# Key blocks kept in the ring across two query groups, first weights in smaller pieces, GpSimd's first loads held back, in an attention and FFN layer on 8 cores

## The diff under test

Three things change.

Key blocks: `scores(1)` reads key blocks 0 and 1 from the buffers in which `scores(0)` left them, and `scores(2)` reads blocks 1, 2 and 3 from where they were for groups 0 and 1; its order of blocks becomes 1, 2, 3, 0, 4, 5. So five 2 MB loads of KR are no longer made. Blocks 0 and 1 also keep their RB. In SyncE's program the second query block (QBo) now follows right behind the load of key block 1 and its RB; before it there was one more key block load. The loads of XR0 for `px(0)`, of the third query block and of RB are issued at other places.

First weights: the 1 MB load of chunks 0 and 1 of Wk becomes two of 512 KB, and so does that of chunks 0 to 3 of Wq; the casts are split the same way, and chunk 0 of the first product waits for the first halves only.

GpSimd: its casting loads are not issued before the first piece of Wq has landed.

Beside these, two semaphores of VectorE (`s_skb`, `s_bq`) are replaced by its general counter.

```diff
--- before.py
+++ after.py
@@ -24,9 +24,14 @@
 NKB = [2, 4, 6, 8]
 
 
+S_ORDER = [[0, 1], [0, 1, 2, 3], [1, 2, 3, 0, 4, 5], list(range(8))]
+
+HELD = {(1, 0): (0, 0), (1, 1): (0, 1), (2, 1): (0, 1), (2, 2): (1, 2), (2, 3): (1, 3)}
+
+
 def s_units(g):
 
-    return [(s, t) for s in range(2 * g + 2) for t in range(4) if s <= (4 * g + t) // 2]
+    return [(s, t) for s in S_ORDER[g] for t in range(4) if s <= (4 * g + t) // 2]
 
 
 S_BASE = [sum(len(s_units(h)) for h in range(g)) for g in range(5)]
@@ -68,15 +73,21 @@
 
 
 PX_BANK = [6, 7, 0, 1]
+
+
+def slab_done(g, s):
+
+    return S_BASE[g] + 1 + max(x for x, (q, t) in enumerate(s_units(g)) if q == s)
 
 
 def ring_uses():
     uses = []
     for g, kind in ((0, 'S'), (1, 'S'), (2, 'S'), (1, 'X'), (3, 'S'), (2, 'X'), (3, 'X')):
         if kind == 'S':
-            for s in range(2 * g + 2):
-                done = S_BASE[g] + len([1 for (q, t) in s_units(g) if q <= s])
-                uses.append((kind, g, s, done))
+            for s in S_ORDER[g]:
+                if (g, s) not in HELD:
+                    last = max([g] + [h for (h, q), first in HELD.items() if first == (g, s)])
+                    uses.append((kind, g, s, slab_done(last, s)))
         else:
             for h in range(8):
                 uses.append((kind, g, h, 16 * g + 2 * h + 2))
@@ -85,8 +96,13 @@
 
 USES = ring_uses()
 USE_IX = {(k, g, i): n for n, (k, g, i, d) in enumerate(USES)}
-RB_IX = {(g, i): n for n, (k, g, i, d) in enumerate([u for u in USES if u[0] == 'S'])}
-RB_DONE = [d for (k, g, i, d) in USES if k == 'S']
+for _now, (_g, _s) in HELD.items():
+    USE_IX[('S',) + _now] = USE_IX[('S', _g, _s)]
+
+RB_SEQ = [(g, s) for g in range(4) for s in S_ORDER[g] if (g, s) not in ((1, 0), (1, 1))]
+RB_IX = {gs: m for m, gs in enumerate(RB_SEQ)}
+RB_IX[1, 0], RB_IX[1, 1] = RB_IX[0, 0], RB_IX[0, 1]
+RB_DONE = [slab_done(1 if m < 2 else g, s) for m, (g, s) in enumerate(RB_SEQ)]
 
 
 ITEMS = [('nat', t) for t in range(16)]
@@ -243,7 +259,7 @@
         s_id, s_idb, s_cst = sem("ident_loaded"), sem("identb_loaded"), sem("consts_set")
         s_w0, s_w1, s_wq, s_fl = sems("w0_loaded", 4), sems("wk1_loaded", 2), sems("wq_loaded", 8), sems("fk_loaded", 4)
         s_w0b = sems("w0_second_loaded", 4)
-        s_h0, s_c0d, s_c0a = sems("first_weights_loaded", 4), sem("first_cast_by_vector"), sem("first_cast_by_scalar")
+        s_h0, s_c0d, s_c0a = sems("first_weights_loaded", 6), sem("first_cast_by_vector"), sem("first_cast_by_scalar")
         s_m, s_me = sem("m_units"), sem("m_evicted")
         s_ld = sems("ring_item_loaded", 4)
         s_p1, s_sum, s_sq, s_am, s_sd, s_mm, s_r, s_xn = sem("act_sums"), sem("row_means"), sem("squares_done"), sem("abs_max_done"), sem("sd_done"), sem("square_max_done"), sem("row_scales_done"), sem("xn_done")
@@ -254,7 +270,7 @@
         s_bc, s_xm, s_xc, s_nx = sem("mu_a_spread"), sem("xt_centred"), sem("xc_done"), sem("nx_done")
         s_nxst, s_xcs = sems("nxT_stored", 2), sems("xcT_stored", 2)
         s_q, s_qe, s_qst = sem("q_units"), sem("q_evicted"), sems("q_stored", 2)
-        s_skb, s_fb, s_bq = sem("skb_done"), sem("bias_loaded"), sem("bias_quantized")
+        s_fb = sem("bias_loaded")
         s_nkl, s_nxl = sems("nk_loaded", 12), sems("nxb_loaded", 4)
         s_f, s_u, s_ry, s_ny, s_nyst = sem("ffn_units"), sem("u_evicted"), sem("ry_done"), sem("ny_done"), sems("ny_stored", 4)
         s_mob, s_muo, s_xo, s_xos = sem("other_mu_spread"), sem("muo_copied"), sem("xco_done"), sems("xco_stored", 2)
@@ -308,10 +324,12 @@
                     if c == 0:
                         p.wait_ge(s_c0a, 1)
                         p.wait_ge(s_c0d, 1)
+                    elif c == 1:
+                        p.wait_ge(s_c0a, 2)
                     elif c == 2:
-                        p.wait_ge(s_c0d, 2)
+                        p.wait_ge(s_c0d, 3)
                     elif c == 4:
-                        p.wait_ge(s_c0d, 3)
+                        p.wait_ge(s_c0d, 4)
                         p.wait_ge(s_w0[1], 16)
                     elif c % 4 == 0:
                         p.wait_ge(s_w0[c // 4], 32)
@@ -571,10 +589,13 @@
                         a.wait_ge(s_nkst[z % 2], 16 * (z // 2))
                     a.activation(NKS[z % 2], x.rearrange("p (f c) -> p c f", c=16), AF.Copy).then_inc(s_nk, 1)
 
-                a.dma_start(out=RG[1], in_=wq0[:, 0:4, :].rearrange("p c e -> p (c e)")).then_inc(s_h0[1], 16)
+                for c in range(2):
+                    a.dma_start(out=RG[1][:, 1024 * c:1024 * c + 1024],
+                                in_=wq0[:, 2 * c:2 * c + 2, :].rearrange("p c e -> p (c e)")).then_inc(s_h0[1 + 4 * c], 16)
                 a.dma_start(out=RG[3], in_=wk[0][:, 4:6, :].rearrange("p c e -> p (c e)")).then_inc(s_h0[3], 16)
-                a.wait_ge(s_h0[0], 16)
-                a.activation(WK[:, 0, 0:2, :].rearrange("p c e -> p (c e)"), RG[0], AF.Copy).then_inc(s_c0a, 1)
+                for c in range(2):
+                    a.wait_ge(s_h0[4 * c], 16)
+                    a.activation(WK[:, 0, c, :], RG[0][:, 1024 * c:1024 * c + 1024], AF.Copy).then_inc(s_c0a, 1)
                 a.wait_ge(s_cst, 3)
                 for u in range(64):
                     m_evict(u)
@@ -769,7 +790,7 @@
                     row = bank(7)[:, 128:256].rearrange("p (f o) -> p f o", o=1).to_broadcast([128, 128, 16])
                     if z == 0:
                         v.wait_ge(s_m, 64)
-                    v.reciprocal(SKB[:, 128 * z:128 * z + 128], bank(7)[:, 128:256]).then_inc(s_skb, 1)
+                    v.reciprocal(SKB[:, 128 * z:128 * z + 128], bank(7)[:, 128:256]).then_inc(s_dv, one())
                     if z < 11:
                         v.tensor_tensor(x, x, row, op=ALU.mult).then_inc(s_kq, 1)
                     else:
@@ -801,8 +822,10 @@
                 v.memset(EPS, 1e-5).then_inc(s_cst, 1)
                 v.memset(CMAG, MAGIC).then_inc(s_cst, 1)
                 v.memset(CNMAG, -MAGIC).then_inc(s_cst, 1)
-                v.wait_ge(s_h0[1], 16)
-                v.tensor_copy(WQ0[:, 0:4, :].rearrange("p c e -> p (c e)"), RG[1]).then_inc(s_c0d, 1)
+                for c in range(2):
+                    v.wait_ge(s_h0[1 + 4 * c], 16)
+                    v.tensor_copy(WQ0[:, 2 * c:2 * c + 2, :].rearrange("p c e -> p (c e)"),
+                                  RG[1][:, 1024 * c:1024 * c + 1024]).then_inc(s_c0d, 1)
                 v.wait_ge(s_h0[2], 16)
                 v.tensor_copy(WK[:, 0, 2:4, :].rearrange("p c e -> p (c e)"), RG[2]).then_inc(s_c0d, 1)
                 v.wait_ge(s_h0[3], 16)
@@ -840,9 +863,8 @@
                 wait_small()
                 v.tensor_scalar(BQB, BQB, TMP[:, 19:20], MAGIC, op0=ALU.mult, op1=ALU.add).then_inc(s_dv, one())
                 wait_small()
-                v.tensor_scalar(BQB, BQB, MAGIC, TMP[:, 18:19], op0=ALU.subtract, op1=ALU.mult).then_inc(s_bq, 1)
-                v.wait_ge(s_skb, 16)
-                v.wait_ge(s_bq, 1)
+                v.tensor_scalar(BQB, BQB, MAGIC, TMP[:, 18:19], op0=ALU.subtract, op1=ALU.mult).then_inc(s_dv, one())
+                wait_small()
 
 
                 def u_evict(x):
@@ -986,6 +1008,7 @@
 
             @block.gpsimd
             def _(g):
+                g.wait_ge(s_h0[1], 16)
                 for j in range(1, 4):
                     g.dma_start(out=WQ0[:, 4 * j:4 * j + 4, :].rearrange("p c e -> p (c e)"),
                                 in_=wq0[:, 4 * j:4 * j + 4, :].rearrange("p c e -> p (c e)")).then_inc(s_w0[j], 16)
@@ -1138,10 +1161,6 @@
                         for j in range(2):
                             sp.wait_ge(s_xos[j], 64 * (x // 2 + 1))
                         sp.dma_start(out=KR[n % 3], in_=xcT_d[x]).then_inc(s_rg[n % 3], 16)
-                        if n == 2:
-                            q_load(1)
-                        if n > 0:
-                            rb_load(g, x)
                     else:
                         w = 8 * (g + 1)
                         sp.dma_start(out=XR[n % 3][:, 0:w, :], in_=xn_d[x][:, 0:w, :]).then_inc(s_rg[n % 3], 16)
@@ -1200,12 +1219,13 @@
                     sp.dma_start(out=WS[b], in_=wv[j // 4][:, 4 * (j % 4):4 * (j % 4) + 4, :].rearrange("p c e -> p (c e)")).then_inc(s_wvl[b], 16)
 
 
-                sp.dma_start(out=RG[0], in_=wk[0][:, 0:2, :].rearrange("p c e -> p (c e)")).then_inc(s_h0[0], 16)
+                for c in range(2):
+                    sp.dma_start(out=RG[0][:, 1024 * c:1024 * c + 1024], in_=wk[0][:, c, :]).then_inc(s_h0[4 * c], 16)
                 sp.dma_start(out=RG[2], in_=wk[0][:, 2:4, :].rearrange("p c e -> p (c e)")).then_inc(s_h0[2], 16)
                 sp.dma_start(out=identf, in_=identI).then_inc(s_id, 16)
 
-                sp.wait_ge(s_c0a, 1)
-                sp.wait_ge(s_c0d, 3)
+                sp.wait_ge(s_c0a, 2)
+                sp.wait_ge(s_c0d, 4)
                 for h in range(2):
                     sp.wait_ge(s_wq[4 + h], 16)
```

(24 more changed lines are left out.)

## The computation

```python
xn = layernorm(x)                                   # over the 2048 features, no weights
K, Q, V = xn @ Wk.T, xn @ Wq.T, xn @ Wv.T           # 2048 x 2048 each
scores = Q @ K.T / sqrt(2048), causal mask, softmax
attn = round(probs @ V, 4 decimals)
xq = fake_quant(xn, 8 bits, per row); kq = fake_quant(kernel, 8 bits, per column)
y = relu(xq @ kq + fake_quant(bias, 8 bits))
out = x + attn + fake_quant(y, 8 bits, per row)
```

## Baseline

| | us |
|---|---|
| median of 3 timed runs | 1460.93 (1451.22 to 1464.36) |
| the profiled execution | 1448.48 |
| its span on the slowest core, and on all eight | 1446.9 (1434.2 to 1446.9) |
| TensorE busy in that span | 1397.6 (97%) |
| VectorE, ScalarE, GpSimd busy | 642.6, 523.9, 148.5 |
| HBM traffic over the span | 241 GB/s |

### One profiled run, no edit

The page is one execution under the profiler, slowest core; times in us unless marked ns, Lnnn a source line. Parts: engine busy times, 40 slices in busy tenths (PEclk is TensorE's granted clock), DMA queues, the critical chain, the costliest instruction groups (busy, mean ns, idle before and its releaser), DMA issues.

```text
span 1446.9 us, 18707 instructions; the slowest of 8 cores (1434.2 to 1446.9 us)
## 1 busy us (share of the span) xinstructions
PE 1397.6 (97%) x6945; PEld 667.8 (46%) x6945; DVE 642.6 (44%) x823; ACT 523.9 (36%) x598; POOL 148.5 (10%) x135
## 2 busy tenths in 40 slices
PE   5999999999999899999979899999999999999998
PEld 2444444444544344444435445544555444444443
DVE  1027875676765366576635234133422111063233
ACT  0228873546453646573201302300241000253334
POOL 3000001010111232551600000000000000000000
PEclk9999999999999999999989999999999999999999
DMA  9998778888969677989679455764659998087642
GB/s 211 170 228 223 232 233 251 251 261 260 291 249 354 228 218 216 344 283 320 202 259 306 177 197 202 225 250 140 215 180 335 322 335 320 15 268 259 243 160 87
DMA packets 94824, 344.35 MB, mean 238 GB/s; under 512 B 7792, under 2 KB 49040, under 8 KB 69264
## 3 DMA queue, kind: packets, MB, share of 16 engines
q1 hardware_dynamic: 33552, 247.68, 52.1%
q0 software_dynamic: 13744, 55.61, 14.3%
q10 hardware_dynamic: 47440, 39.87, 8.8%
HBM read 269.75 MB, written 78.66 MB: 241 GB/s over the span
## 4 chain that ended last, share of the span: by engine, by line
PE 84%; DMA 9%; DVE 3%; ACT 3%; issue 1%; ACTq 0%; DVEq 0%; SPq 0%
PE pspool L436 15%; PE pspool L462 15%; PE pspool L491 15%; PE pspool L341 13%; PE pspool L361 13%; PE pspool L386 8%; DMA xn_d<-XN 5%; PE pspool L322 2%; DMA RG<-wk 1%; DMA QBo<-q_d 1%; DVE U L868 1%; DMA pxT_d<-PXS 1%; PE pspool L409 1%; DVE TMP L870 1%; ACT XN L529 1%
## 5 line engine op out<-in xcount | busy, mean ns | idle before, releaser
L361 PE MATMUL pspool<-XC,M 128*128 128x512 bf16 x1024 | 228.9, 382 | 5.1 <-ACT QO L595 5.1
L491 PE MATMUL pspool<-WV,PXB 128*128 128x512 bf16 x1024 | 221.2, 379 | 0.9 <-ACT PXS L676 0.9
L436 PE MATMUL pspool<-KR,QBe 128*128 128x512 bf16 (+1 forms) x928 | 192.2, 370 | 4.2 <-ACT PXS L676 4.2
L341 PE MATMUL pspool<-WK,WQ 128*128 128x512 bf16 x896 | 193.7, 379 | 1.8 <-ACT M L549 1.8
L361 PEld LDWEIGHTS pspool<-XC,M 128*128 128x128 bf16 x1024 | 100.5, 98 | 121.6 <-issue 9.3
L491 PEld LDWEIGHTS pspool<-WV,PXB 128*128 128x128 bf16 x1024 | 100.1, 98 | 121.9 <-issue 1.3
L462 PE MATMUL pspool<-PTb,XR 128*128 128x512 bf16 (+3 forms) x768 | 147.5, 352 | 0.0
L436 PEld LDWEIGHTS pspool<-KR,QBe 128*128 128x128 bf16 x928 | 91.1, 98 | 105.1 <-issue 7.4
L341 PEld LDWEIGHTS pspool<-WK,WQ 128*128 128x128 bf16 x896 | 87.6, 98 | 107.5 <-issue 2.2
L656 ACT ACTIVATE PB<-SRall,TMP,SQ 128x1024 bf16<-128x1024 f32 (+3 forms) x40 | 44.3, 1109 | 209.6 <-DVE TMP L909 196.4
L676 ACT ACTIVATE PXS<-pspool 128x512 bf16<-128x512 f32 x64 | 38.1, 595 | 203.1 <-PE pspool L462 198.8
(11 more groups left out here) (125 smaller groups left out, 1436.0 us busy)
## 6 DMA issues: line engine op xcount, KB each, us to landing
KR<-xcT_d SPq DMA_DIRECT2D x20, 2048.0 KB, 12.6
RG<-xo SPq DMA_DIRECT2D x16, 1024.0 KB, 6.3
xn_d<-XN ACTq DMA_DIRECT2D x32, 512.0 KB, 9.9
RG<-xoT SPq DMA_DIRECT2D x16, 1024.0 KB, 6.3
FR<-fker SPq DMA_DIRECT2D x16, 1024.0 KB, 10.9
RG<-xe SPq DMA_DIRECT2D x16, 1024.0 KB, 6.4
RG<-xeT SPq DMA_DIRECT2D x16, 1024.0 KB, 11.4
WS<-wv SPq DMA_DIRECT2D x16, 1024.0 KB, 14.8
```

What stands on the lines that cost most here:

```text
L341: i = p.matmul(bank(b), w, WK[:, h, c, 512 * n:512 * n + 512], start=(c == 0), stop=(c == 15))
L361: i = p.matmul(bank(b), Mt[k // 8][:, k % 8, c, :], XC[n % 2][:, c, :], start=(c == 0), stop=(c == 15))
L436: i = p.matmul(o, QB[g][:, c, 128 * t:128 * t + 128], mv, start=(c == 0), stop=(c == 15))
L491: j = p.matmul(bank(x % 8), PXB[g % 2][:, c, 128 * t:128 * t + 128], WV[:, k, c, :], start=(c == 0), stop=(c == 15))
```

## Measured

Change in run time: -0.85%.

| | before | after |
|---|---|---|
| median of 17 runs, us | 1458.87 | 1444.43 |
| ratio, 95% interval | | 0.9915 (0.9888 to 0.9941) |
| the profiled execution, us | 1448.48 | 1446.96 |
| spans of the eight cores | 1434.2 to 1446.9 | 1431.1 to 1445.4 |
| TensorE busy on the slowest core | 1397.6 | 1398.9 |

0.85% of 1458.87 is about 12.4 us. The two profiled executions differ by 1.5 us only; each is one run, and they lie on opposite sides of their kernels' medians.

The account below looks back on a forecast made before the run. TensorE, busy 97% of the span, was taken to set the time, leaving only waits and slow-clock stretches: 8.5 and 2.4 us at scores(1), 3.5 at the start, perhaps 1 before scores(2); total 15.5, 1460.9 to 1445 us, range 1435 to 1457.

Parts of the forecast that it names:

- The wait: At the start of scores(1), TensorE's 9.41 us wait for the second query block shrinks to about 0.9 us: 8.5 won.
- the right bound: At scores(1): besides the query block's landing by about 730 us, the eviction of the last score, ending at 730.66.
- the end of the issue of the second half: Second half of the query block cannot go before about 721.3 us, as it waits for the last FFN tile.
- The slow clock after the wait: In scores(1), the 48 matmuls after the wait take 10.4 us instead of 12.85: 2.4 us more come back.
- The start: First product: half-size first pieces and no casting loads beside them let TensorE begin earlier; 3.5 us won.
- The first matmul: At the start, where TensorE waited 16.1 us, it begins near 9 us.
- the second pair of Wk chunks: At the start, this 1 MB load sets the real pace; the long matmul stretch begins at about 19 us, not 23.73.
- its strongest other side: Held casting loads stop TensorE repeatedly at low clock, some 15 us, and the query block lands late: about 1468 us.
- The wait ahead of `scores(2)`: The 3.33 us wait for ScalarE's evictions loses perhaps 1 us, with less key traffic beside its stores.
- The other dropped key loads were hidden and give nothing: Dropped key loads other than the block ahead of the second query block were hidden, so dropping them wins nothing.
- The total: Whole kernel: 15.5 us won, from 1460.9 to 1445 us, range 1435 to 1457.
- faster by over 1%: Whole kernel: chance 0.54 for this outcome, against 0.42 for within 1% and 0.04 for slower.

Follow-up runs that it names:

- the second profile of after: Profile from running the whole change again, no edit, beside the kernel before on one chip: ratio 0.9934, slowest core of a die 1434.9 us against 1445.8.

## Review

### Why the prediction was right in total, and which steps of it missed

**The main cause.** The gain comes from the query block for `scores(1)` landing before TensorE needs it, in a kernel that no longer loads the key block that stood ahead of it in SyncE's queue. Before, TensorE stood for 9.41 us there on the slowest core; after, for 0.94. With the key block part alone the slowest core of a die took 1435.7 us instead of 1445.5, which is 9.8 of the 10.9 us that the whole change gave in a direct comparison on another chip. Two runs show that both halves of the edit are needed. With the loads dropped but one key block put ahead of the query block again, the wait was back (up to 7.0 us) and the kernel was 6.8 us slower than with the key block part alone (margin 3.0; that run also had the new start, which by itself moved the time by 0.4 us, margin 1.9); with the query block moved ahead but key block 0 still loaded, TensorE waited 4.1 to 5.8 us for that key block and the ratio was 1.0007. The Trainium skill ("DMA: Bandwidth & Descriptors", Queues, rings and completion order) says that each DMA engine takes the descriptors of one queue in ring order. The trace agrees: the halves took 14.8 and 17.6 us to land with a 2 MB key block ahead of them, 8.7 and 9.5 us without it.

**The wait, forecast to shrink from 9.4 to about 0.9 us: right**, with the right bound. What it waits for now is the eviction of the last score, as forecast (0.94 us). It was close on the slowest core of after: the query block landed 0.55 us before TensorE went on (on the other cores 0.6 to 5.2), and where TensorE had waited for it, in the kernel before, it went on 0.35 to 0.44 us after the landing. The forecast took 721.3 us for the end of the issue of the second half; that is where this issue began, 721.6 is where it ended, and nothing hangs on the 0.3 us.

**The slow clock after the wait, forecast to give back 2.4 us: right.** The first 48 matmuls of `scores(1)` took 12.85 us before and 10.52 after. In the run in which the wait came back at 7.01 us they took 11.79, and with a wait of 5.63 us they took 12.79; after 0.94 us no matmul was slow. The granted clock on the slowest core of before was 0.58 of full speed in the first 5.7 us behind the wait and 1.00 after that. Slow matmuls start 0.43 us apart and fast ones 0.217, which are the levels of 1.2 and 2.4 GHz. The Trainium skill ("TensorE: Matmul & The Clock Gate", Part 1) calls this a throttle that an idle array falls back to and activity releases. The traces agree: the first eleven matmuls behind the 9.41 us were slow, none behind the 0.94 us.

**The start, forecast to win 3.5 us: this step missed; it wins nothing that can be measured.** With the smaller first pieces and the held casting loads alone, the key blocks as before, it moved the slowest core of a die by +0.4 us (margin 1.9). The first matmul did come earlier, at 12.5 us instead of 16.1 (9.0 to 12.6 over all cores and runs with this start), though not at 9 as a rule. The prediction put the second pair of Wk chunks at 19 us; TensorE had it at 22.6, against 23.7 before. It reckoned with no casting loads beside these weights. But GpSimd waits only for the first piece of Wq, which landed at about 10 us, and the second pair landed 10 us later. What the plain float32 loads moved in each stretch (all queues but GpSimd's, means of eight cores, GB/s), and when the second pair had landed (mean, us):

| | 3 to 9 us | 9 to 15 us | 15 to 21 us | second pair landed |
|---|---|---|---|---|
| before | 244 | 185 | 230 | 22.4 |
| after | 231 | 320 | 140 | 20.2 |
| after, without the hold | 214 | 181 | 230 | 23.7 |

So the hold speeds the float32 loads up from 9 to 15 us only. From 15 to 21 us the casting loads took 56% of the DMA engines' time, against 32% before, just where the second pair had to land: it gained 2.2 us and not 4.7. These are the windows of core 1 of after (span, us of PE, PEld, DVE, ACT and POOL busy, granted clock, DMA share, GB/s):

```profile
3.00:9.00 6.00, 0.00 (x0) 0.00 (x0) 0.00 (x0) 0.00 (x0) 0.00 (x0) 1.00 0.96 205
9.00:15.00 6.00, 2.48 (x6) 0.87 (x7) 1.55 (x2) 3.40 (x3) 4.31 (x8) 1.00 1.00 326
15.00:21.00 6.00, 2.41 (x11) 0.92 (x9) 0.00 (x0) 0.00 (x0) 6.00 (x13) 1.00 0.99 248
21.00:27.00 6.00, 4.37 (x15) 1.71 (x16) 2.41 (x2) 0.00 (x0) 3.77 (x5) 0.72 1.04 171
27.00:33.00 6.00, 6.00 (x29) 2.74 (x28) 0.00 (x0) 0.00 (x0) 0.00 (x0) 1.00 1.05 167
```

The DMA engines are full from the first window on, in this kernel as in the one before (0.95 on that core from 3 to 9 us), and once the last float32 piece has landed, at about 22 us, they carry the casting loads, at 167 to 171 GB/s of what lands. That this volume, and not the first pieces, sets the end of the first product is read from these shares; no run with fewer bytes was made. The early start only turned into waits: 5.22 us for the second pair of chunks, with slow matmuls behind it (granted clock 0.72 in that window; 80 matmuls in 18.77 us where 17.4 would do), 0.37 us for Wk and 2.49 us for the next Wq, again with slow matmuls behind (32 in 8.75 us, 6.9 at full speed). So a first matmul 3.6 us earlier went with a rest of M 1.6 us later, slowest core against slowest core, and 0.4 to 1.0 us later in the mean of the eight. The waits for late casting loads are the mechanism which the prediction named as its strongest other side, in a mild form. Yet taking the hold out does not help: those waits went, but the second pair landed at 23.7 us instead of 20.2, and the rest of M began at 53.0 us instead of 50.5 to 51.2. Why the smaller pieces without the hold landed later than the whole ones of before (23.7 against 22.4 us) stays open.

**The wait ahead of `scores(2)`, forecast to lose 1 us: right on the slowest core, and too small on the others.** It fell from 3.33 to 2.44 us, and on the slowest core the whole stage fell by the same 0.9 (27.3 to 26.5). But on the seven other cores of before TensorE also stood inside `px(0)` (0.4 to 2.5 us) for ScalarE, which stood for its own stores. The stage went from 28.7 us (mean of eight, up to 30.4) to 26.5 on every core. DMA issues and queues in `px(0)`, first core 4 of before (788 to 814 us), then core 1 of after (787 to 812 us):

```profile
q1 hardware_dynamic: 714, 6.57, 69.2%
q10 hardware_dynamic: 2016, 1.84, 20.5%
...
pxT_d<-PXS ACTq DMA_DIRECT2D x15, 128.0 KB, 7.2
```

```profile
pxT_d<-PXS ACTq DMA_DIRECT2D x15, 128.0 KB, 1.9
```

The key blocks for `scores(2)` held 69% of the DMA engines' time while the 128 KB stores of `px(0)` went out, and a store landed after 7.2 us; with those loads dropped it landed after 1.9. ScalarE reuses eight buffers, so late stores stop it, and it stops TensorE: on core 1 of before ScalarE stood 5.2 us for its stores and TensorE 2.2 us for ScalarE inside the stage. "The other dropped key loads were hidden and give nothing" held on the slowest core and failed on the seven others: the loads were early enough themselves, but they slowed the stores beside them. Two runs agree: with all loads kept and only the query block moved ahead the stage took 27.4 to 32.3 us on four cores, with the loads dropped and a key block ahead of the query block 26.4 to 27.9. With the 0.9 us of the wait this is worth 2.2 us on a mean core. It did not add to the forecast time, since the slowest core of that execution was the one without it.

**The total, forecast 1445 us, measured 1444.43: right, but so close by luck.** The middle gave 11.7 us on core 4 of the profiles (102.6 us from `scores(0)` to `scores(2)` before, 90.9 in the second profile of after), as 8.5 us of waiting, 2.3 of slow clock and 0.9 ahead of `scores(2)`; 11 for the wait and its slow clock and 1 for `scores(2)` were forecast. The start gave none of its 3.5 us. That makes about 12 us of the 15.5 forecast, and the measured ratio of 0.9915 is 12.4 us. The time came out close all the same because other things made up for the 3 us: the sum was taken from 1460.93 us, the median of three runs, while 17 runs of the kernel before have 1458.87, and the medians of the 17 runs of each kernel lie 14.4 us apart, 2.0 more than the ratio says. The chance was put at 0.54 on faster by over 1%; it came out at 0.85% (0.59 to 1.12%), and the 3.5 us of the start are more than that gap.

**Why one core's wait sets the size.** Before, the wait for QBo differed by core, 1.7 to 9.4 us in one execution, and the slowest core was the one that waited longest. After, no core waits for it. When the whole change was run again beside the kernel before, the mean over the cores of a die fell by 6.7 us (1439.9 to 1433.2), the slowest core of a die by 10.9. The prediction read the slowest core's rows only, and since the time is that of the slowest core, this was the right size; a mean core would have given too little.

**Left open.** In the first profile of after, three cores lost 4 to 8 us in the FFN stage, with a wait of up to 5.5 us for the row scales of the other half's rows (L318). None of the eight cores of the second profile had it, and one core of before lost 2. On one more core of the first profile one of VectorE's passes over the last FFN tile took 6.5 us instead of 2.4, and TensorE stood 3.65 us for it inside `scores(0)`, which with the slow matmuls behind cost 6.6 us (25.0 from `scores(0)` to `scores(1)`, where most cores take 18.4); the same was seen on one core with the key block part alone and on one with the start alone, and on no core of before. Whether the change makes either likelier was not tried. How the whole change would stand against the key part alone on one chip was not run either; from their separate runs against the kernel before (10.9, margin 1.1, and 9.8, margin 2.2) no difference can be told.

### What to carry to other kernels

Before a stage, look at what the queue has in front of the operand that lands last, and remove or postpone it; then look at what the stage reads next, since moving one load ahead of another only renames the wait unless the second is no longer needed. A load that is early enough for its own reader can still cost time through the stores beside it, if an engine reuses their buffers. An earlier first matmul was worth nothing here, where the DMA engines were full up to the end of that stage: count the bytes to the last operand, not only to the first.

### What was not expected of the hardware

Holding back the casting loads did not make the plain float32 loads faster in the first microseconds: from 3 to 9 us they moved 231 GB/s with nothing beside them and 244 in the kernel before (means of eight cores), with the DMA engines full in both. From 9 to 15 us it made them much faster, 320 GB/s against 185. On the slowest core of after the first 512 KB piece of Wk landed 8.7 us after its issue and the second 11.6; the whole 1 MB had taken 11.5 on the slowest core of before. A 128 KB store beside another queue that held 69% of the DMA time took 7.2 us to land, and 1.9 us without it.
